# Fewer, larger transfers around attention, no copies of the half chunk, and LayerNorm applied by ScalarE

## The diff under test

- Each attention unit stacks its chunks in two groups instead of three or four chunks one by one. `QPB` holds two chunks per buffer, the order of the chunks in layer 0 becomes q, q, k, k, and the score matmuls wait for both groups.
- `HX` and its transfers are gone. The down projection multiplies the half chunk in place, as eight matmuls over 64 rows in two row groups and two PSUM banks (`z`), ahead of the other chunks; the unit holds both banks from there on.
- The maxima row takes one transfer instead of two, the broadcast from scratch two instead of four.
- LayerNorm is applied by ScalarE as scale times x plus offset, one value of each per row; GpSimd makes the offset with two more small operations. VectorE no longer has the normalization.
- The mask operand is broadcast in the access pattern, `ID` has a semaphore of its own, `ONE` moves, and the orders of all engines and the PSUM bank assignment are new.

```diff
-FRONT = [(0, 2, 1, 3), (2, 0, 1)]
+FRONT = [(0, 1, 2, 3), (2, 0, 1)]
+GROUPS = [((0, 1), (2, 3)), ((2,), (0, 1))]
...
-STK, ROW = 96, 32
+STK, ROW = 96, 16
...
-        QPB = sb("QPB", [P, 2, 2, T], F16)
+        QPB = sb("QPB", [P, 2, 2, 2, T], F16)
...
-                if c == "h":
-
-                    w.wait_ge(f_down, 4 * i)
-                    s = FC - 1
-                    for j in range(2):
-                        w.wait_ge((f_hi, f_lo)[j], FC * i + 1)
-                        for z in range(2):
-                            e.dma_start(HX[64 * j:64 * j + 64, z, :],
-                                        HH[j][64 * z:64 * z + 64, s * T:s * T + T // 2]).then_inc(f_hx, 16)
...
                     for blk, j in (((0, 0), (2, 0), (1, 1)) if is_q else ((0, 0), (1, 0), (2, 1))):
                         if j == 1:
-                            wait_qlo(w, i)
+                            wait_qlo(w, last_chunk(i))
                         for a in range(2):
                             r0 = 64 * a + 16 * blk
-                            e.dma_start((SQ if is_q else SK)[z][r0:r0 + 16, s0:s0 + ns, :],
-                                        QPB[a * width // 2:(a + 1) * width // 2, i % 2, j, :]).then_inc(a_stk[ch][z], 16)
+                            e.dma_start((SQ if is_q else SK)[z][r0:r0 + 16, 0:ns, :],
+                                        QPB[a * width // 2:(a + 1) * width // 2, i % 2, j, 0:len(chunks), :]
+                                        ).then_inc(a_stk[0 if is_q else 1][z], 16)
...
-                    for a in range(2):
-                        e.dma_start(SQ[n % 2][64 * a + 54:64 * a + 55, 2 * g:2 * g + 2, :].rearrange("o h (t q) -> o (h t) q", t=NT),
-                                    NM[8 * a:8 * a + 8, g, :]).then_inc(a_row[g], 16)
+                    e.dma_start(SQ[n % 2][54:119:64, 2 * g:2 * g + 2, :].rearrange("o h (t q) -> o (h t) q", t=NT),
+                                NM[:, g, :]).then_inc(a_row[g], 16)
...
-                    for a in range(4):
-                        src = scratch[n % 2, u, 16 * a:16 * a + 16, :].rearrange("(o s) t -> o (s t)", o=1)
-                        e.dma_start(RB[32 * a:32 * a + 32, u, :], src.to_broadcast([16, 2 * T])).then_inc(t_si[u], 16)
+                    src = scratch[n % 2, u].rearrange("(a g s) t -> a g (s t)", a=4, g=2)
+                    for g in range(2):
+                        e.dma_start(RB[g:P:2, u, :], src[:, g, :].unsqueeze(1).to_broadcast([4, 16, T])).then_inc(t_si[u], 16)
...
+                elif c == "z":
+
+                    l = FFNS[i][1]
+                    wait_bank(w, "z", i)
+                    o = two_banks("z", i)
...
+                    s = FC - 1
+                    for j in range(2):
+                        w.wait_ge((f_hi, f_lo)[j], FC * i + 1)
+                        for q in range(2):
+                            for z in range(2):
+                                e.matmul(o[:, z, q * D:(q + 1) * D], HH[j][64 * z:64 * z + 64, s * T + q * P:s * T + (q + 1) * P],
+                                         WD[l][64 * z:64 * z + 64, s, :], start=j == 0 and q == 0, stop=False,
+                                         skip_group_check=True)
                 elif c == "d":
...
-                    w.wait_ge(f_hx, 64 * (f + 1))
-                    e.matmul(o[:, q * D:(q + 1) * D], HX[:, z, q * P:(q + 1) * P], WD[l][:, FC - 1, :],
-                             start=False, stop=True).then_inc(f_down, 1)
...
-                    for ch in ((g // 2, 2 + g // 2) if l == 0 else (g // 2, 2)):
-                        w.wait_ge(a_stk[ch][n % 2], STK * (n // 2 + 1))
+                    wait_stacked(w, 2 * n)
+                    wait_stacked(w, 2 * n + 1)
...
+                elif c == "X":
+
+                    b = FFNS[i][0]
+                    w.wait_ge(f_off, i + 1)
+                    w.wait_ge(f_turn, 2 * i)
+                    for t in range(NT):
+                        e.activation(XN[0][:, t, :], X[:, NT * b + t, :], ACT.Identity, bias=OFF[0][:, t:t + 1],
+                                     scale=YR[0][:, t:t + 1]).then_inc(f_xn, 1)
...
-            def ln_apply(z, ln, xv):
-                for t in range(NT):
-                    e.tensor_scalar(XN[z][:, t, :], xv[:, t, :], MV[z][:, t, 0:1], YR[z][:, t:t + 1],
-                                    ALU.subtract, ALU.mult).then_inc(ln, 1)
...
+                    e.tensor_scalar(OFF[1][:, :], MV[1][:, :, 0], -1.0, None, ALU.mult).then_inc(a_mean, 1)
                     w.wait_ge(a_ve, i + 1)
                     e.tensor_tensor(YR[1][:, :], VE[1][:, :], HALF[:, :], ALU.pow).then_inc(a_rt, 1)
+                    w.wait_ge(a_mean, i + 1)
+                    w.wait_ge(a_rt, i + 1)
+                    e.tensor_tensor(OFF[1][:, :], OFF[1][:, :], YR[1][:, :], ALU.mult).then_inc(a_off, 1)
```

More of the change, by code:

```diff
@@ L70, with group_of, last_chunk @@
 V0 = [0, *accumulate(NV)]
-LNF = [14 if l == 0 else 12 for _, l, _ in FFNS]
+LNF = [10 if l == 0 else 8 for _, l, _ in FFNS]
 LNF0 = [0, *accumulate(LNF)]
-LNA = [12] * NA
+LNA = [8] * NA
 LNA0 = [0, *accumulate(LNA)]
+def group_of(i):
+    n, ci = unit_of(NQ, i)
+    groups, ch = GROUPS[ATT[n][1]], FRONT[ATT[n][1]][ci]
+    k = 0 if ch in groups[0] else 1
+    return 2 * n + k, groups[k].index(ch)
+def last_chunk(gi):
+    n, k = divmod(gi, 2)
+    groups = GROUPS[ATT[n][1]]
+    return Q0[n] + len(groups[0]) - 1 + (len(groups[1]) if k else 0)
@@ L85 @@
[L85 to L89, removed]
@@ new lines @@
+        "sdsmsmsmsxmpsmsmsmsmxsmmpssmsmxsmsmmmspsxsmsmsmsmpsvmvsxmsmsmuuspmqsqmsmoosxmoosqmspmqsmttggGGsgGsgs"
+        "GzxgmGgmGpmsmsmdsdmdsdmxsmmmpvsvsxsuumtstmqsqmgsGmgsGpmqsxmqsgmGsgmGsgpmGsgmGsomxsomosomspmsmszdmdst"
+        "tmxddsmggGGgGgGzgGgGpsvmvsmuddddsxmusmsmspmqsqmqsxmosomsmttmpsgsGmgsGmxsgmGsgmGsgmGsgmGsomxsompszdmd"
+        "sdmdsttmpsggGGgGgzGgGgGmxvsmuusmddddsqmqsqmpsmosxomtstmmpggGGsgzGsgmGsgmGsgmGsxmomomdsdsdsdmptstmxsm"
+        "mpggGGgzGgGgGsgGsvumuooddddsxmqsqmqsmoosttmpsmggGGgGzgGgGgGsxmtsmtddddsmsmpsmgsGxgmGsgmsmGspmsmsmsmx"
@@ new lines @@
+        "gsmGmspsvmsmuusxgGmsqmqsqmpsmsmsxomsmoompssomsgmGsxmsmpsmsmsmsxtmsmtmpsvsmsggmxsGGmsmspmsgmGszxmdsdm"
+        "dsdmgsGmgsGmososxspzgsGsosospsddpttddggGGgzGgGgGgGooooddddttggGGgzGgGgGgGdddd",
+    "dve":
+        "NwNttshshsshhwwNsshhttNsshhwdwwdswhnsshhswhttwwsshhdsuhuwdsshnhpsqhrpwqwrdttdpsqnrphqsrhusuhsshphqps"
+        "qrrhmmmmmmmmdpmqprqdrmmnmmmmmmmmmmcmmmmmmmmCmcmmmuumCpqmropmqorNpmqprqcrttmmsshhmshshmsChsmhmmmdmdmN"
+        "mmmcmuutmtpqCrphqmrhmmpmqprqhrmmhmhmchmomomNCmmmdmttdmsnhsshhshsshhmcmuddmNumCmmlmllmommttmmchhmmhmh"
+        "mhmhmomNCmdmdnttmschshshshshsmhCmuumddmNlllmmomtmtmhchhmhmhmhmmoCNdmdmntmtmmshschshshshshCmuouddmNll"
+        "mlmotNtmmhhhhhhmmttddnmmmcmhhmmhmCmmmmhmmcmuuhmlmlmClmmmmomomcNhmmmmmmmmmCttmcmhhmmmmhCmdmdmhmhmocho"
+        "NdCttcdhhhhhChooNddtthhhhhhdd",
@@ new lines @@
+    "act":
+        "wwXxxwXttwhhttwwhhtwxxtwwhhXtwtwhhtthttYxxhhhyyttXthhhttthqhqYhQxxvvQqttqyyQhYQthtthqhqthQQhnqqeeeQe"
+        "QenoeeeeneoeeeneeeoeneeeecoevvneeeyyeYocqeqeQneeqQeoqXeQxxQttehhtethehntcthoheeeeneoXevenyyxeexvqecq"
+        "teQhteQhoqneqetQehQtethoehtehneeeoceeXexxnettthYhhthttoehhvveyenyeeceXoQeQQneeexxoeettehnhetehtehteh"
+        "tehnecoeeXexxoYttehththhtthncvehyyeeQQeQXoenexexotthehtehtehtehtehnceeeXoxexneYotththhtthehtechyyven"
+        "QeQQXexexoetXhtthhthtthehnxexeeoYenettehhetehoceeenteehoeveyyneteQhQeQcoeeeneoeeetenehXoeeeexnexcoev"
+        "eetnteeeoecteneehhhtehteheeneoteeheeoeXcoxxtthhthtthchthXxxtthhthtthhth",
@@ L119 @@
+        "2146021416024671024362034203420342034204202023624060432670143267302607302607264702463026470267645607"
+        "6723465246256240642706234207420642064206245604265042605462320634203624062401624062462416021420264026"
+        "4023640264056204562034602406214062146046021406120461204160216206102323456451023454671012342367012",
 }
@@ L185, in macaron_kernel @@
         YR = [sb(f"YR{i}", [P, NT]) for i in range(2)]
+        OFF = [sb(f"OFF{i}", [P, NT]) for i in range(2)]
         HALF = sb("HALF", [P, NT])
@@ L218, in macaron_kernel @@
         p_act, p_pool, p_dve, p_pe = sem("p_act"), sem("p_pool"), sem("p_dve"), sem("p_pe")
-        f_ln, f_ve, f_mean, f_rt = sem("f_ln"), sem("f_ve"), sem("f_mean"), sem("f_rt")
+        f_ln, f_ve, f_mean, f_rt, f_off, f_xn = (sem(f"f_{n}") for n in ("ln", "ve", "mean", "rt", "off", "xn"))
         f_turn, f_xhi, f_xlo = sem("f_turn"), sem("f_xhi"), sem("f_xlo")
         f_gate, f_up, f_tanh, f_silu, f_h = sem("f_gate"), sem("f_up"), sem("f_tanh"), sem("f_silu"), sem("f_h")
-        f_hi, f_lo, f_hx = sem("f_hi"), sem("f_lo"), sem("f_hx")
+        f_hi, f_lo = sem("f_hi"), sem("f_lo")
         f_down, f_ds, f_res = sem("f_down"), sem("f_ds"), [sem("f_res0"), sem("f_res1")]
-        a_ln, a_ve, a_rt = sem("a_ln"), sem("a_ve"), sem("a_rt")
+        a_ln, a_ve, a_mean, a_rt, a_off, a_xn = (sem(f"a_{n}") for n in ("ln", "ve", "mean", "rt", "off", "xn"))
```

(91 more changed lines are left out.)

124 lines of the change are left out of this document (45 added, 79 removed).

## The computation

```python
def _layernorm(x, axis=-1, eps=1e-05):
    m = jnp.mean(x, axis=axis, keepdims=True)
    v = jnp.var(x, axis=axis, keepdims=True)
    return (x - m) / jnp.sqrt(v + eps)

x = x + 0.5 * _L0_ffn_ref(_layernorm(x), ...)   # silu(gate) * up, 704 hidden, dequantized weights
x = x + _L0_attn_ref(_layernorm(x), ...)        # 16 heads of 16, rotary q and k, causal softmax
x = x + 0.5 * _L0_ffn_ref(_layernorm(x), ...)
x = x + 0.5 * _L1_ffn_ref(_layernorm(x), ...)   # sigmoid(x1) * x2, 704 hidden, ternary weights
x = x + _L1_attn_ref(_layernorm(x), ...)        # 16 heads of 16, 4 key/value heads, ALiBi, causal
x = x + 0.5 * _L1_ffn_ref(_layernorm(x), ...)
```

## The kernel as it stood

| | |
|---|---|
| median of three runs | 669.16 us (667.82 to 671.53) |
| time of the profiled execution, its span | 674.1 us, 672.3 us |
| TensorE matmuls busy | 581.4 us (86%) in 5706 |
| VectorE busy | 520.2 us (77%) in 902 |
| ScalarE busy | 361.6 us (54%) in 548 |
| GpSimd busy | 246.3 us (37%) in 239 |
| mean granted TensorE clock | 0.946 of full speed |
| DMA packets, bytes | 30802, 34.02 MB |

### Profiler output for the unedited kernel

How to read it: one execution, slowest core, us unless ns; L and a number is a source line. 1 busy time by engine, 2 the same in 40 slices (tenths; PEclk the granted TensorE clock), 3 DMA queues, 4 the chain that set the end, 5 groups by cost and what they waited for, 6 DMA issues and landing times.

```text
span 672.3 us, 14271 instructions
## 1 busy us (share of the span) xinstructions
PE 581.4 (86%) x5706; PEld 321.7 (48%) x5706; DVE 520.2 (77%) x902; ACT 361.6 (54%) x548; POOL 246.3 (37%) x239
## 2 busy tenths in 40 slices
PE   2889649989987889899999989999797998999986
PEld 1355325535544444455556455554354553554553
DVE  5989998899876978976797977977476877577352
ACT  4725215665544635566555755764465545467432
POOL 6654543273431372532222442204212442013143
PEclk9999956999978989899999999999798999999999
DMA  9500110122121020211201021120211002221311
GB/s 355 211 5 6 55 48 2 24 78 54 54 62 28 15 69 17 69 26 24 56 25 42 18 54 49 20 51 6 63 36 35 8 10 54 73 43 23 80 38 40
DMA packets 30802, 34.02 MB, mean 51 GB/s; under 512 B 9696, under 2 KB 24416, under 8 KB 30456
## 3 DMA queue, kind: packets, MB, share of 16 engines
q1 hardware_dynamic: 30736, 33.11, 17.5%
HBM read 13.82 MB, written 2.36 MB: 24 GB/s over the span
## 4 chain that ended last, share of the span: by engine, by line
PE 45%; DVE 17%; SPq 11%; DMA 8%; ACT 7%; issue 6%; POOL 6%; POOLq 0%; DVEq 0%; ACTq 0%
PE PS L510 10%; PE PS L619 8%; PE PS L528 6%; SPq L398 4%; ACT PB L733 3%; PE PS L580 3%; PE PS L601 3%; DVE XN L768 3%; DMA RB<-scratch 3%; SPq L425 3%; PE PS L546 3%; SPq L441 2%; PE PS L634 2%; DMA scratch<-DC 2%; DVE MX L923 2%
## 5 line engine op out<-in xcount | busy, mean ns | idle before, releaser
L733 ACT ACTIVATE PB<-PS 128x1024 f32<-128x1024 f32 x160 | 159.2, 1023 | 56.7 <-PE PS L460 55.7
L923 DVE TENSOR_REDUCE MX<-PS 128x2 f32<-128x1024 f32 (+2 forms) x192 | 156.9, 859 | 16.4 <-PE PS L460 16.0
L990 POOL TENSOR_TENSOR HH<-TH,HH 128x512 f16<-128x512 f32 (+1 forms) x96 | 105.6, 1112 | 157.2 <-ACT HH L692 157.0
L510 PE MATMUL PS<-XT,WGU 128*128 128x512 f16 x640 | 153.4, 386 | 4.0 <-DVE TH L874 2.3
L510 PEld LDWEIGHTS PS<-XT,WGU 128*128 128x128 f16 x640 | 57.5, 99 | 76.2 <-issue 8.1
L460 PE MATMUL PS<-MASKM,MASKW 64*128 64x128 bf16 (+1 forms) x1280 | 85.4, 212 | 0.0
L580 PE MATMUL PS<-SK,SQ 54*128 54x256 f16 (+3 forms) x512 | 65.6, 317 | 22.6 <-DVE TH L864 8.6
L619 PE MATMUL PS<-PB,V 128*32 128x512 f32 (+3 forms) x1024 | 82.5, 466 | 1.9 <-ACT PB L733 1.8
L601 PE MATMUL PS<-SQ,SK 55*128 55x384 f16 (+3 forms) x512 | 63.9, 311 | 23.2 <-DMA SQ<-NM 13.7
L528 PE MATMUL PS<-WD,HH 128*128 128x256 f16 x640 | 82.1, 278 | 2.0 <-POOL HH L990 2.0
L460 PEld LDWEIGHTS PS<-MASKM,MASKW 64*128 64x128 bf16 x1280 | 60.1, 99 | 28.7 <-issue 5.2
(11 more groups left out here) (87 smaller groups left out, 741.7 us busy)
## 6 DMA issues: line engine op xcount, KB each, us to landing
SQ<-QPB SPq DMA_DIRECT2D x96, 64.0 KB, 2.6
OC<-OT SPq DMA_DIRECT2D x64, 64.0 KB, 2.4
RB<-scratch SPq DMA_DIRECT2D x64, 64.0 KB, 2.2
SK<-QPB SPq DMA_DIRECT2D x48, 64.0 KB, 2.6
HX<-HH SPq DMA_DIRECT2D x64, 32.0 KB, 1.9
out<-X SPq DMA_DIRECT2D x4, 512.0 KB, 2.6
PB<-wd SPq DMA_DIRECT2D x2, 768.0 KB, 10.7
PB<-gu SPq DMA_DIRECT2D x2, 704.0 KB, 5.8
```

The lines of the kernel that those rows point to most:

```text
L510: m = e.matmul(o[:, :], WGU[l][:, k, col:col + P], XT[0][j][:, k, :], start=first, stop=last)
L733: e.activation(PB[Q % 2][:, j, :, :], two_banks("s", i), ACT.Exp, scale=0.25).then_inc(a_exp, 1)
L923: e.tensor_reduce(MX[:, Q % 4, :, pr, t], o[:, :, col:col + (t + 1) * P], AX.X, ALU.max, negate=True).then_inc(a_max, 1)
L990: e.tensor_tensor(HH[1][:, s * T:s * T + wd], TH[:, i % 3, 0:wd], HH[0][:, s * T:s * T + wd], ALU.subtract).then_inc(f_lo, 1)
```

## On the chip

The kernel now needs 3.3% less time.

The changed kernel takes 647.17 us, the median of four runs (645.45 to 647.91). The ratio to the kernel before is 0.967, with a 95% interval of 0.9632 to 0.9708. The forecast was 652 us with a range of 638 to 666.

What follows compares the result with a forecast made beforehand. VectorE was taken to bound the first 100 us, TensorE most of the rest, with pauses where attention waits for transfers. The terms 7 + 7 + 4 - 1 = 17 us gave 652 us, range 638 to 666.

Steps and rivals of the forecast that it cites:

- The transfers: SyncE queue: about 200 issues go, some 120 us of queue, mostly hidden; 4 us counted as exposed before row and sum transfers.
- Each of the last broadcasts: End of the kernel: 1.2 us of exposed issue time gained in each broadcast, part of the 4 us for transfers.
- The normalization off VectorE: 50.0 us leaves VectorE; 7 us gained in the first 100 us, 7 us of the middle's pauses through earlier score banks.
- the prediction's rival: ScalarE, now later with exponentials, gives freed VectorE time back; with non-overlapping half chunk matmuls 675 us; slower had chance 0.11.
- The half chunk keeps its time: Down projection: the half chunk keeps its matmul time, 17.6 us in 64 records before, if the two row groups overlap.
- The rival, matmuls that don't overlap: The half chunk's 128 matmuls do not overlap in pairs, adding up to 17.6 us; part of the 675 us case.
- First scores wait for all four chunks: Attention and LayerNorm: larger transfers land later, first scores wait, two small GpSimd steps join each LayerNorm; 1 us back.

## Review

### Why the prediction was right, and where its sum was wrong

The forecast was 652 us, the measurement 647.17. The total was right in part by luck: the LayerNorm was put about 7 us too high and the transfers about 11 us too low, and these two errors largely cancelled.

**The cause.** The gain of 21 to 22 us comes mainly from work taken out of the SyncE queue, with the LayerNorm second. With the transfers and the normalization as in the kernel before and only the new orders, with the half chunk multiplied in place, kept, the kernel took 670.32 us; with the normalization alone put back on VectorE it took 654.40 us. By their ratios to the kernel before (0.999 and 0.9769; the changed kernel has 0.967), the transfers together are worth 14.8 us and the normalization 6.6 us. One by one in the changed kernel, putting the 104 transfers of the stacking and the maxima rows back cost 17.2 us (664.14 us), and putting 64 small transfers back where the half chunk's copies would stand cost 11.0 us (658.48 us). The mechanism that the traces show is one queue in order. An issue takes about 0.6 us of it, and a short exchange that TensorE needs soon stands behind long ones that nobody needs yet: with the stacking and the rows split again, a row of maxima was ready at 329.38 us and issued at 337.61 us, behind twelve stacking issues, and TensorE stood idle for 4.02 us. Across the 32 rows, the mean delay from the maxima being ready to the row's first issue fell from 0.99 us before the change to 0.41, and the second issue, which came at 1.75 us, is gone; TensorE's wait for rows fell from 13.7 to 4.0 us. How much of the 14.8 us is issue time and how much the load on the DMA engines was not separated: cutting the stacking into as many transfers on 8 engines instead of 16 cost 10 us more.

**The transfers: of 120 us of queue time, 4 us were counted as exposed.** This step failed by size. Most of it is hidden, but what wasn't hidden was worth 14.8 us for all transfers together, not 4. The sum counted the issues in front of the two last broadcasts and did not work out how long a row or a sum waits behind other units' issues. That can be read before: the end of each maxima copy on ScalarE against the start of its issue on SyncE's queue, and 13.7 us of TensorE's waits for the rows.

**Each of the last broadcasts was to gain 1.2 us by two issues fewer.** This had the wrong sign. From the first issue to the product, two transfers took 5.29 us and four had taken 4.45 us before the change; with four transfers put back, the changed kernel took 644.09 us, 4.1 us less, though the intervals overlap slightly. The two-way form spreads each transfer over 4 DMA engines instead of 16, which is seen in the trace as 4 packets of 4 bytes at the end of each transfer, one for each engine used, in the place of 16.

**The normalization off VectorE: 7 us in the first 100 us, 7 us in the middle.** This is about twice too large. In the first 100 us the kernel before has 16 of these instructions, of four units and not five, but 10.5 us in sum, as counted. The measured share is 6.6 us: the first exponential of the softmax came 4.6 us later with the normalization back on VectorE, the last one 6.9 us. The forecast place of the first part was right for this term, and the middle gave about 2.3 us of the 7. For the whole change the place was wrong: TensorE's idle time in the first 200 us fell by only 1.5 us, between 200 and 600 us by 20.9 us. The term also depends on ScalarE's order, as the prediction's rival said: the same move on the old orders made the kernel 12 us slower (682.67 us), as TensorE's waits for exponentials rose from 2.7 + 2.7 to 6.6 + 5.2 us.

**The half chunk keeps its time if the row groups overlap.** This was right. The pairs of matmuls start 3 to 5 ns apart, and a unit's eight take the time of four. The rival, matmuls that don't overlap, is ruled out by the trace. Its price of 17.6 us was too high in any case, because that is a sum of durations which overlap: a full matmul followed its forerunner after 109 ns, so 64 more would have cost about 7 us by my estimate from that distance.

**First scores wait for all four chunks, and two more small GpSimd steps: 1 us back.** This was not measured alone. The first exponential did come at 124 us instead of 101 us, while other units filled TensorE from 70 to 100 us.

**The new orders.** The prediction gave them no term. With the new orders and the half chunk in place, but the old transfers and LayerNorm, the kernel took 670.32 us, ratio 0.999 to the kernel before. So they gain nothing by themselves. On the old orders, LayerNorm on ScalarE with the row in one transfer took 672.99 us, which gained nothing either. That run lacked the grouped stacking and the half chunk in place, so whether these alone would pay on the old orders stays open, as does another place for the LayerNorm in ScalarE's order. The single effects sum to 30.7 us (17.2 + 11.0 + 6.6 - 4.1) where undoing all gives 21.4 us: they overlap, and none is a fixed share of the gain.

### What to carry to other kernels

When all transfers go through one queue, measure for each short exchange on the path how long it stands ready before it is issued, and price an issue removed by what stands behind it, not by the share of the queue's time. Before joining transfers, look at how many DMA engines the joined one uses, by counting the 4-byte packets that close it, and at its size. Two transfers of 128 KB on 4 engines were slower than four of 64 KB on 16, while a row of 4 KB in one transfer on 2 engines was worth 8 us against two on 8 engines each. Work moved to an engine with room also needs a place in that engine's order: on the old orders the moved LayerNorm delayed the exponentials that TensorE waits for.

### What the runs showed beyond what was expected

- The stacking's same bytes in the same number of issues cost 10 us more when each transfer had 8 rows instead of 16 (667.46 against 656.92 us), with 2 KB pieces instead of 1 KB. The larger pieces did not help; the closing packets fit 8 DMA engines for each transfer instead of 16, and two such transfers on the chain of waits took 4.1 and 4.9 us where the median with 16 was 2.5 us.
- The new orders shorten the exchange of the softmax sums strongly even with the old transfers and LayerNorm, from a mean of 16.18 to 12.05 us, chiefly because VectorE's reciprocal ends 3.30 us after the gathering is issued instead of 8.81 us. This did not shorten the kernel (0.999). TensorE's waits for what comes of it fell from 7.0 to 2.2 us, and other waits took their place, such as 10.7 us for VectorE's copies of the transposed rows.
- On 128 x 256 elements, ScalarE's normalization takes 583 to 602 ns an instruction. On VectorE the median was 406 ns, but some instructions took 1.2 us and more, and the mean was 581 ns. In sum the engine time hardly changed: 50.0 us on VectorE before, 49.7 us on ScalarE after.
